# Other engines for part of the statistics and column sums of a two-convolution block, and 85 nested chunks instead of 61

### Which function is being tuned?

```python
def _quant_ste(x, bits):                  # 8 bits: n = 127
    n = float(2 ** (bits - 1) - 1)
    s = jnp.max(jnp.abs(x)) + 1e-12
    return jnp.round(x / s * n) / n * s   # in value
def _qconv(x, w):                         # both quantized, 3x3, padding 1
    ...
def _bn(x, gamma, beta):                  # mean and variance over (0, 2, 3)
    ...
out = _qconv(x, w1)                       # x: (32, 128, 56, 56) f32
out = relu(_bn(out, gamma1, beta1))
out = _qconv(out, w2)
out = relu(_bn(out, gamma2, beta2) + x)
```

### What was edited?

Three things change in the first convolution. For images 1 to 30, chunk 0 is no longer measured by VectorE's two `bn_stats` but by two passes of ScalarE with an accumulated output (sum and sum of squares about a pivot), one after chunk 2's copies and one after chunk 3's; a few small operations on GpSimd and VectorE in the last image turn them into a mean and a variance. The even column sums of an image's second half are made by VectorE instead of GpSimd. Chunk 1 is nested too in the images whose number is no multiple of 4, which makes 85 nested chunks of 128 (61 before); GpSimd makes the odd column sums of chunks 0 and 1 one after the other.

```diff
-NESTED = [(p, c) for p in range(1, B) for c in (0, 2) if (p, c) != (B - 1, 2)]
+NESTED = [(p, c) for p in range(1, B) for c in (0, 1, 2) if (p, c) != (B - 1, 2) and (c != 1 or p % 4 != 0)]
 BY_ACT = (0, 1)
-COUNTED = B * CH - len(BY_ACT)
+
+ONE_BY_ACT = range(1, B - 1)
+COUNTED = B * CH - len(BY_ACT) - len(ONE_BY_ACT)
...
+        def counted_by(p):
+
+            return (p + 1) * CH - min(p, len(ONE_BY_ACT))
+
+        def v12_before(p):
+
+            return len(FIRST) + p - 1
+
...
                 sp.wait_ge(aggregated, p + 1)
+                if p > 0:
+                    sp.wait_ge(one_measured, 2 * p)
...
                     pool.wait_ge(shared_done, half_free(p + 1, h))
-                    add_cols(p + 1, h, 0, PAIRS // 2 + 1)
-                    if (p + 1, c - 1) in NESTED:
-                        add_cols_odd(p + 1, c - 1)
+                    if h == 0:
+                        add_cols(p + 1, h, 0, PAIRS // 2 + 1)
+                    for quarter in (c - 1, c):
+                        if (p + 1, quarter) in NESTED:
+                            add_cols_odd(p + 1, quarter)
+                if (p, c) == (B - 1, 0):
+                    pool.wait_ge(own_done, (B - 1) * CH)
+                    pool.wait_ge(one_measured, 2 * len(ONE_BY_ACT))
+                    nc.gpsimd.memset(act_sets[:, :, 0:1], float(2 * CN)).then_inc(count_set, 1)
...
-            pool.wait_ge(own_done, B * CH)
+            pool.wait_ge(combined, B * CH)
             nc.gpsimd.memset(q[:, :, 0:HP:HP - 1, :], 0.0).then_inc(edge_cleared, 1)
...
-                    elif p > 0 and c % 2 == 0:
-                        pe.wait_ge(v12_ready, added + c // 2 + 1)
+                    elif p > 0 and c == 0:
+                        pe.wait_ge(v12_ready, v12_before(p) + 1)
+                    elif p > 0 and c == 2:
+                        pe.wait_ge(v12_half1_ready, p)
...
+            def measure_one(p, n):
+
+                act.wait_ge(combined, p * CH + 1)
+                act.wait_ge(pivot_ready, 1)
+                if p > 1 or n > 0:
+                    act.wait_ge(one_measured, 2 * (p - 1) + n)
+                nc.scalar.activation(unread.rearrange("p (x n) -> p x n", x=4), y1_chunk(p * CH),
+                                     (ACT.Identity, ACT.Square)[n], bias=v("minus_pivot"),
+                                     accum_out=(act_sums, act_squares)[n][:, p - 1:p]).then_inc(one_measured, 1)
+
...
                         quantize(p + 1, c)
+                    elif p in ONE_BY_ACT:
+                        measure_one(p, c - 2)
...
                 add_rows(p, h, 0, PAIRS // 2)
+                if h == 1:
+                    lines = q[:, p % 2, PAIRS:PAIRS + PAIRS + 1:2, :]
+                    nc.vector.tensor_tensor(v12[:, 1], lines[:, :, 0:W2], lines[:, :, HELD:HELD + W2],
+                                            ALU.add).then_inc(v12_half1_ready, 1)
...
-                nc.vector.memset(others[:, 0:1], float((B - 1) * HW))
+                nc.vector.memset(others[:, 0:1], float((B - 1) * HW - len(ONE_BY_ACT) * 2 * CN))
+                nc.vector.memset(others_by_act[:, 0:1], float(len(ONE_BY_ACT) * 2 * CN))
...
+                dve.wait_ge(act_sets_ready, 2)
+                link(nc.vector.bn_aggr(others_by_act[:, 1:3], act_sets.rearrange("p b s -> p (b s)")))
...
             def aggregate(p):
-                dve.wait_ge(counted, (p + 1) * CH)
+                dve.wait_ge(counted, counted_by(p))
+                own_sets = stats[:, p % 2, 2:] if p in ONE_BY_ACT else stats[:, p % 2]
...
-                elif 0 < g <= B * CH - CH:
+                elif 0 < g <= B * CH - CH and not (c == 1 and p in ONE_BY_ACT):
                     count(g - 1)
```

More of the change, by code:

```diff
@@ L156, in build_program @@
         KEPT = used[0]
-        sets = small(2 * CH * 2 * 6 + B - TAILS + TAILS * TAIL)
+        sets = small(2 * CH * 2 * 6 + 6 + 3 * len(BY_ACT) + 3 * len(ONE_BY_ACT))
+        unread = small(2 * CN // 4, mybir.dt.uint8)
         stats = sets[:, 0:2 * CH * 2 * 6].rearrange("p (m c s) -> p m c s", m=2, s=6)
-        x_max = sets[:, 2 * CH * 2 * 6:]
-        others = sets[:, 2 * CH * 2 * 6:2 * CH * 2 * 6 + 3]
+        x_max = sets[:, 2 * CH * 2 * 6:2 * CH * 2 * 6 + B - TAILS + TAILS * TAIL]
+        others, others_by_act = (sets[:, 2 * CH * 2 * 6 + 3 * k:2 * CH * 2 * 6 + 3 * k + 3] for k in range(2))
         LAST = (CH + len(BY_ACT)) * 2 * 6 - 3 * len(BY_ACT)
-        last_sets = sets[:, LAST:2 * CH * 2 * 6 + 3]
-        free = 2 * CH * 2 * 6 + 3
+        last_sets = sets[:, LAST:2 * CH * 2 * 6 + 6]
+        free = 2 * CH * 2 * 6 + 6
         sums = sets[:, free:free + 2 * len(BY_ACT)]
         squares = sets[:, free + 2 * len(BY_ACT):free + 3 * len(BY_ACT)]
+        free += 3 * len(BY_ACT)
+        act_sums, act_squares, act_powers = (sets[:, free + k * len(ONE_BY_ACT):free + (k + 1) * len(ONE_BY_ACT)]
+                                             for k in range(3))
         UNUSED = used[0]
@@ L192, in build_program @@
         stats2 = by_image[:, 0:6 * B].rearrange("p (b s) -> p b s", s=6)
+        idle_q = q[:, (B - 2) % 2].rearrange("p h w -> p (h w)").bitcast(F32)
+        act_sets = idle_q[:, 4 * CN:4 * CN + 3 * len(ONE_BY_ACT)].rearrange("p (b s) -> p b s", s=3)
         pars = sb("pars", [P, 4], F32)
@@ L231, in build_program @@
         squared = sem("squared")
+        one_measured = sem("one_measured")
+        count_set = sem("count_set")
+        powers_ready = sem("powers_ready")
+        act_sets_ready = sem("act_sets_ready")
+        v12_half1_ready = sem("v12_half1_ready")
         set_ready = sem("set_ready")
@@ L422, in _ @@
                     pool.wait_ge(shared_done, half_free(p + 1, h))
-                    add_cols(p + 1, h, 0, PAIRS // 2 + 1)
-                    if (p + 1, c - 1) in NESTED:
-                        add_cols_odd(p + 1, c - 1)
+                    if h == 0:
[7 more added lines that the diff above has]
+                    nc.gpsimd.memset(act_sets[:, :, 0:1], float(2 * CN)).then_inc(count_set, 1)
+                    pool.wait_ge(count_set, 1)
+                    nc.gpsimd.tensor_tensor(act_powers, act_sums, act_sums, ALU.mult).then_inc(powers_ready, 1)
+                    pool.wait_ge(pivot_ready, 1)
+                    nc.gpsimd.tensor_scalar(act_sets[:, :, 1], act_sums, 1.0 / (2 * CN), triples[:, 0, 1:2],
+                                            ALU.mult, ALU.add).then_inc(act_sets_ready, 1)
+                    pool.wait_ge(powers_ready, 1)
+                    nc.gpsimd.tensor_scalar(act_powers, act_powers, -1.0 / (2 * CN), None, ALU.mult).then_inc(powers_ready, 1)
+                    pool.wait_ge(powers_ready, 2)
+                    nc.gpsimd.tensor_tensor(act_sets[:, :, 2], act_powers, act_squares, ALU.add).then_inc(act_sets_ready, 1)
             pool.wait_ge(measured, len(BY_ACT))
@@ L668, in _ @@
             nc.vector.memset(part2[:], 1.0)
-            link(nc.vector.memset(triples, 1.0))
+            link(nc.vector.memset(triples, float(CH - 1)))
+            link(nc.vector.memset(triples[:, 0, 0:1], float(CH)))
             def max_of_all(k, whole):
@@ L797, in aggregate_others @@
                 dve.wait_ge(aggregated, B - 1)
-                nc.vector.memset(others[:, 0:1], float((B - 1) * HW))
+                nc.vector.memset(others[:, 0:1], float((B - 1) * HW - len(ONE_BY_ACT) * 2 * CN))
+                nc.vector.memset(others_by_act[:, 0:1], float(len(ONE_BY_ACT) * 2 * CN))
                 for k in range(len(BY_ACT)):
                     nc.vector.memset(last_sets[:, 3 * k:3 * k + 1], float(2 * CN))
+                dve.wait_ge(act_sets_ready, 2)
+                link(nc.vector.bn_aggr(others_by_act[:, 1:3], act_sets.rearrange("p b s -> p (b s)")))
+                link(nc.vector.tensor_tensor(triples[:, 0:B - 1, 2], triples[:, 0:B - 1, 2], triples[:, 0:B - 1, 0],
+                                             ALU.mult))
                 link(nc.vector.bn_aggr(others[:, 1:3], triples[:, 0:B - 1, :].rearrange("p b s -> p (b s)")))
-                link_later(nc.vector.tensor_scalar(others[:, 2:3], others[:, 2:3], float((B - 1) * HW), None, ALU.mult))
+                link_later(nc.vector.tensor_scalar(others[:, 2:3], others[:, 2:3],
+                                                   float((B - 1) * HW - len(ONE_BY_ACT) * 2 * CN), None, ALU.mult))
+                link_later(nc.vector.tensor_scalar(others_by_act[:, 2:3], others_by_act[:, 2:3],
+                                                   float(len(ONE_BY_ACT) * 2 * CN), None, ALU.mult))
             def aggregate(p):
-                dve.wait_ge(counted, (p + 1) * CH)
+                dve.wait_ge(counted, counted_by(p))
+                own_sets = stats[:, p % 2, 2:] if p in ONE_BY_ACT else stats[:, p % 2]
                 nc.vector.bn_aggr(triples[:, p, 1:3],
-                                  stats[:, p % 2].rearrange("p c s -> p (c s)")).then_inc(aggregated, 1)
```

(6 more changed lines are left out.)

### What does the profiler show before the change?

One profiled execution on the slowest core, in us unless ns is written; L12 is line 12 of the kernel. 1 busy time (PEld: TensorE's weight loads), 2 busy tenths in 40 slices (PEclk: granted clock), 3 DMA queues, 4 the chain that ended last, 5 costly groups with the idle time before them and its releaser, 6 DMA issues.

```text
span 594.9 us, 10888 instructions; the slowest of 8 cores (590.3 to 594.9 us)
## 1 busy us (share of the span) xinstructions
PE 397.7 (67%) x4314; PEld 304.8 (51%) x4314; DVE 508.2 (85%) x836; ACT 277.3 (47%) x382; POOL 281.4 (47%) x268
## 2 busy tenths in 40 slices
PE   0000000000499999999999999999999987888810
PEld 0000000000258778878778878778888656655510
DVE  1199997767879999999999999999999976687584
ACT  0000000000036675766657566675756476676655
POOL 4000000000048999999999999999999600000000
PEclk9999999999999999999999999999999999899965
DMA  8999999999903999999999993000000289999998
GB/s 238 319 331 327 343 340 333 334 334 330 312 9 150 262 318 340 318 328 327 317 321 322 326 312 136 1 2 1 1 2 2 44 262 319 339 338 339 332 361 307
DMA packets 18482, 148.34 MB, mean 249 GB/s; under 512 B 2176, under 2 KB 3712, under 8 KB 8064
## 3 DMA queue, kind: packets, MB, share of 16 engines
q1 hardware_dynamic: 17568, 146.26, 74.6%
q10 hardware_dynamic: 864, 1.39, 0.9%
HBM read 113.92 MB, written 33.72 MB: 248 GB/s over the span
## 4 chain that ended last, share of the span: by engine, by line
PE 64%; DMA 21%; DVE 8%; issue 3%; ACT 2%; POOL 0%; another core or an unknown queue 0%; ACTq 0%; DVEq 0%
PE psum L524 22%; DMA ring<-x 16%; PE psum L476 15%; PE psum L558 12%; PE psum L474 8%; DMA ring<-gamma_rows 4%; PE psum L506 4%; DVE ring L711 3%; ACT ring L649 2%; PE psum L512 2%; PE psum L456 2%; DVE ring L748 1%; DVE taps_and_x L917 1%; DVE q L777 0%; DVE ring L785 0%
## 5 line engine op out<-in xcount | busy, mean ns | idle before, releaser
L415 POOL TENSOR_TENSOR ring<-ring 128x392 f32<-128x392 f32 (+1 forms) x128 | 183.5, 1434 | 28.3 <-ACT ring L618 24.9
L591 ACT ACTIVATE q<-ring,numbers 128x1680 uint16<-128x1680 f32 (+1 forms) x62 | 106.4, 1717 | 123.3 <-DVE numbers L754 123.3
L524 PE MATMUL psum<-q,taps_and_x 128*128 128x196 f16 x1512 | 153.6, 249 | 0.1
L396 POOL TENSOR_TENSOR ring<-q 128x420 f16<-128x420 f16 (+1 forms) x65 | 59.9, 921 | 164.1 <-DVE q L777 164.1
L524 PEld LDWEIGHTS psum<-q,taps_and_x 128*128 128x128 f16 x1512 | 132.9, 96 | 0.3 <-DVE by_image L785 0.3
L792 DVE BATCH_NORM_STATS2 ring<-ring 128x6 f32<-128x392 f32 x252 | 129.2, 552 | 0.1
L785 DVE CUSTOM_DVE_ANT_1 ring<-psum,ring 128x784 f32<-128x784 f32 x128 | 122.4, 956 | 2.6 <-POOL ring L415 2.5
L711 DVE TENSOR_REDUCE ring<-ring 128x1 f32<-128x3136 f32 x29 | 97.9, 3416 | 18.8 <-DMA ring<-x 18.8
L613 ACT COPY ring<-psum 128x392 f32<-128x392 f32 x128 | 62.2, 486 | 102.5 <-PE psum L476 99.2
L456 PE MATMUL psum<-w_t 128*128 128x384 f16 x92 | 19.2, 353 | 113.7 <-DVE ring L748 113.2
L476 PE MATMUL psum<-u,taps_and_x 128*128 128x392 f16 x256 | 85.3, 333 | 0.2 <-DVE u L766 0.2
(11 more groups left out here) (105 smaller groups left out, 309.8 us busy)
## 6 DMA issues: line engine op xcount, KB each, us to landing
ring<-x SPq DMA_DIRECT2D x46, 1568.0 KB, 37.0
y_spill<-ring SPq DMA_DIRECT2D x17, 1568.0 KB, 14.7
ring<-y_spill SPq DMA_DIRECT2D x15, 1568.0 KB, 24.2
ring<-x SPq DMA_DIRECT2D x12, 392.0 KB, 25.3
ring<-x_own SPq DMA_DIRECT2D x3, 1568.0 KB, 37.8
out<-ring SPq DMA_DIRECT2D x12, 392.0 KB, 5.2
ring<-y_spill SPq DMA_DIRECT2D x2, 784.0 KB, 8.5
ring<-w ACTq DMA_DIRECT2D x2, 576.0 KB, 21.4
```

What stands on the lines that cost most here:

```text
L415: nc.gpsimd.tensor_tensor(here[:, 0:2 * rows].rearrange("p (r k) n -> p r k n", k=2), here[:, 2:4].rearrange("p (r k) n -> p r k n", r=1). ...
L524: mm = pe.matmul(bank, w1_t[:, ODD_ROW * row + 5 * k + weight, :], rows(c, row + 2 * k)[:, :, AT_COL[at_col]:AT_COL[at_col] + W2], start=( ...
L591: nc.scalar.activation(pixels(p, lo, hi), pixels_in(p, lo, hi), ACT.Identity, bias=v("raised"), scale=v("x_steps")).then_inc(q_ready, 1)
```

### How long did it take before?

| what | value |
|---|---|
| time, median of 3 runs | 592.53 us (592.16 to 592.71) |
| the profiled execution: its time, its span | 596.64 us, 594.9 us |
| granted TensorE clock, mean of the slowest core | 0.976 |
| busy in the span: PE, DVE, ACT, POOL | 67%, 85%, 47%, 47% |
| busy from 200 to 240 us: PE, DVE, ACT, POOL | 40.00, 40.00, 27.33, 36.65 us |
| one image in the chain of waits, 204.43 to 213.85 us | 9.42 us |
| waits from 200 to 460 us: ACT for PE; POOL for ACT | 84.3 us; 18.4 us |

### Did it help?

The edit cost 4.9% of the run time.

The changed kernel takes 621.18 us (median of 4; 620.72 to 622.22) against 592.35 us: slower by 28.8 us, a ratio of 1.0488 with a 95% interval of 1.047 to 1.0507. Two executions further down, one of the change without VectorE's even sum (637.05 us) and one of the kernel before beside it (638.57 us), ran in a slower state, at a granted clock of 0.87 to 0.91 on the cores concerned where the others have 0.98, and are left out.

A forecast was written before the change was run, and what follows sets the result against it. TensorE bounded the kernel before at 9.42 us an image; a ring averaging 9.7 us would make it wait, losing 30 x 0.27 = about 8 us, the 4.2 us saving included, from 592.35 to 600.0 us (590.0 to 605.0).

The forecast's parts named there:

- the ring: Once-per-image chain: GpSimd's sums from chunk 1 to 2, VectorE's combine, ScalarE's copies, next chunk 1; 8.55 us before, under 9.42.
- TensorE bounds and 24 more nested chunks save it 4.2 us: On TensorE: each nested chunk streams 392 columns less, 0.18 us; 24 of them 4.2 us, gained only if TensorE need not wait.
- A ring at chunk 1 becomes longer than TensorE's time: From chunk 1's sum to the next image's: 8.55 us before, 9.7 on average after, above what TensorE needs, so TensorE waits.
- The ring takes 10.05 us in two images of four: Chunk 1 to the next image's chunk 1, with both nestings: GpSimd 5.9, combine and readout 1.05, ScalarE 3.1 us.
- GpSimd's stretch at 5.9 us: GpSimd from chunk 1's sum through chunk 2's: nested sum 1.91, even sum 0.92, two odd sums 1.16, sum 1.91; 4.4 before.
- The 1.91: GpSimd's time in us for one nested sum, forecast as (183.5 - 67) / 61; a plain sum takes 1.0.
- 1.05: VectorE's combine (0.96) and its readout, between chunk 2's sum and ScalarE's column copy: about 1.05 us.
- ScalarE's part, 3.1 us: ScalarE's column copy of the next image's chunk 0, a quantization (1.72) and two copies (0.49 each): about 3.1 us with overlap.
- The other two images take 9.5 and 9.15 us: Chunk 1 to the next image's chunk 1 where one of the two nestings lacks: about 9.5 and 9.15 us.
- 0.5 was assumed: VectorE's added even column sum of the second half: about 0.5 us an image, against about 1.0 us of statistics dropped.
- 9.7 us an image on average, 8 us lost: Average over four images, above what TensorE needs: 30 x 0.27 = about 8 us lost, TensorE's 4.2 us already included.

### Why was the prediction too low: the ring was there, but longer, and VectorE's late queue was missing?

The main cause of the 28.8 us is the nesting of chunk 1, the second of an image's four, in three images of four. It puts a longer sum and a second odd column sum on GpSimd, in front of the sum of chunk 2, and this stretch of GpSimd's queue lies on a ring that closes once an image: sums on GpSimd, the combine on VectorE (it adds TensorE's own part from PSUM), copies and a quantization on ScalarE, the next image's chunk 1. The ring took 10.3 to 10.5 us where TensorE had needed 9.42. Four images took 40.94 us instead of 37.67; of these 3.27 us, 2.16 lie in the two steps that the ring sets, and 1.10 in the two steps around the image whose chunk 1 is plain. With the nesting alone taken back, the kernel took 593.5 us. With the nesting left and only the second odd sum put behind chunk 2's sum, the same work in another order, it took 613.7 us instead of 621.2, and the steps between the images concerned fell from 10.50 to 9.97 us.

Point by point:

- "TensorE bounds and 24 more nested chunks save it 4.2 us." The saving never showed, as forecast, because TensorE came to wait: it was busy 186.4 us of 200, where it had been 200.
- "A ring at chunk 1 becomes longer than TensorE's time." Right in its links: after the change the chain of waits shows GpSimd's sums, the combine and ScalarE's column copy in that order, and ScalarE's timeline the quantization and the two copies up to the next image's chunk 1.
- "The ring takes 10.05 us in two images of four." It took 10.3 to 10.5. The forecast priced GpSimd's stretch at 5.9 us, with the sum at 1.91 and two odd sums at 1.16 us. In the trace it is 6.0 to 6.2 us, with up to 2.14 for the sum and 1.41 to 1.46 for the odd sums, while VectorE's sums of two SBUF operands run beside them. For the sum that is the cause: with VectorE's even sum left out it took 1.86 us. For the odd sums it is read from the records (1.11 us for two with no such sum beside them) and not tested. The 1.91 was a little high: split by shape, the kernel before has 1.86 us for a nested sum. From the end of chunk 2's sum to ScalarE's copy it was 1.2 us, where the forecast had 1.05; ScalarE's part, 3.1 us, came out.
- "The other two images take 9.5 and 9.15 us", 18.65 together. From first combine to first combine they took 10.79 and 9.15, 19.94 together. This is the step that failed most: a delayed combine leaves VectorE with a queue (statistics, two combines, `u`, the new even sum), and on the way into a plain chunk 1 this queue reaches TensorE later than the ring does. The forecast had no such path. The new even sum took 1.21 us in it, where 0.5 was assumed. With that sum left out, the step was 9.7 us and the one after it 9.4, and the kernel took 612.9 us. That the forecast's 9.15 was met is chance: from one chunk 1's sum on GpSimd to the next, where its ring begins, the same two steps took 9.80 and 10.33 us.
- "9.7 us an image on average, 8 us lost." The average was 10.24, and 24.9 us were lost in the steady part. Much of both errors has one origin: each engine's instructions were priced as if the other did not run. VectorE's even sum alone stands for 8.3 us of the 21 by which the forecast was too low (612.9 us without it). How costly such a meeting can be showed when all column sums of the first half were moved behind chunk 2's sum: 645.1 us, and 603.1 us when VectorE's even sum, 0.39 us undisturbed, was left out as well.
- What the forecast did not hold at all is the end of the stage: 1.6 us more from the last image's first combine to the second convolution (13.4 us where it was 11.8). With both moves (chunk 0's statistics to ScalarE, the second half's even sums to VectorE) and without the nesting the whole kernel is 1.2 us slower than before, and 0.8 us of that lies there. Which of its steps takes the time stays open.

The Trainium skill says, in "SBUF — State Buffer", section "Who interferes with whom", that a VectorE instruction with two SBUF inputs contends with a GpSimd instruction that reads SBUF, and that one with at most one SBUF input outside the two-port modes does not. The traces agree: VectorE's even sum took 0.39 us where it was not held up, 1.21 and 2.04 us behind GpSimd's sums; a constant written in its place took 0.23 us while those sums ran.

GpSimd's total work is not what bounds the changed kernel: it was busy 179.5 us of 200, and its order alone moved the time both ways, to 613.7 and to 645.1 us. Where it also keeps the second half's even sums and VectorE all the statistics, both are full: with the nesting alone, GpSimd was busy 198.4 and VectorE 199.8 of 200 us, and the kernel took 614.3. So the moves to ScalarE and VectorE did make room, but not at the place of GpSimd's queue where it was needed.

### What carries over to other kernels?

An engine that works through its queue in program order, as GpSimd does in every timeline here, and is busy 92% can still become the limit through that order: add up each ring that closes once per iteration (sum to combine to copy to the next sum) with the new work at its place in the queue, and not only each engine's total. Follow what a late engine does next, too: the forecast failed on the queue behind the delayed combine. And where VectorE adds two SBUF tensors beside a busy GpSimd, price both from records taken while the other runs, since the undisturbed durations sum to too little.

### What did the hardware show that had not been expected?

VectorE's sum of two SBUF tensors and GpSimd's sums hold each other up, and in both directions: VectorE's 128x420 sum went from 0.39 to 1.21 and to 2.04 us behind running GpSimd sums, and GpSimd's 128x784 sum from 1.86 to 2.14 us, a pair of odd sums from 1.11 to 1.44, with a VectorE sum beside them. The delayed VectorE sum ends about when GpSimd's running instruction does (314.25 against 313.99 us in the moved order). VectorE's combine, which reads PSUM and SBUF, stayed at 0.95 to 0.98 us in all of these kernels.

The kernel before showed it already. `u`, too, is a VectorE sum of two SBUF tensors; here it is on average in the kernel before, then once in the kernel after where GpSimd stands idle at its start, then two odd sums of GpSimd with no `u` beside them:

```profile
L766 DVE TENSOR_TENSOR u<-q 128x812 f16<-128x812 f16 x61 | 59.7, 979 | 0.0
...
312.71 0.56 DVE L819 TENSOR_TENSOR u<-q 128x812 f16<-128x812 f16 x1
...
213.33 1.11 POOL L427 TENSOR_TENSOR ring<-q 128x224 f16<-128x224 f16 x2
```

So part of the time in which VectorE counts as busy is time in which it is held up: 0.98 us against 0.56 for each `u` before. An engine that shows no idle time need not be full of work.
